# Decoding the down weights in wide tiles, and scaling the quantised weights turned

## What was changed

The 22 gate and up chunks are decoded as before. The 11 down chunks are read back as 16 rows with eight copies each, so that eight codes are handled at once: VectorE forms two features of 2048 words in place of four of 1024, and TensorE runs 16 matmuls in place of 32, each of which gives high and low halves in alternate rows. ScalarE copies these to a staging tile, and four DMAs for each pair of chunks bring the rows to their places in the down weights. In the quantised step ScalarE scales the turned weights, TensorE turns them to the natural layout in PSUM, and the maxima and the rounding read them there; the loads of the natural-layout weights, the spread row and the products on GpSimd and VectorE are gone. The rounding adds another constant, so that the integers lie in the low 16 bits, and the transposes after it move 16-bit words. `ORDER` is another one.

```diff
-RING = 12
-REPS = 5
+SLOTS = 3
 CODES = 4
-ROWS = 32
-QUARTERS = P // ROWS
-COPIES = P // ROWS
-GROUPS = LUT // COPIES
+R = 32
+QUARTERS = P // R
 PARTS = 2
-TABLE_WORDS = P + LUT + GROUPS * LUT * 5 // 4 + GROUPS // 2
+WIDE_FROM = 22
+ROWS = (32, 16)
+COPIES = tuple(P // rows for rows in ROWS)
+GROUPS = tuple(LUT // copies for copies in COPIES)
+GROUP_OF = (slice(0, GROUPS[0]), slice(GROUPS[0], GROUPS[0] + GROUPS[1]))
+UNIT = QUARTERS * DEC // 2
+UNITS = 6
+STAGES = 2
+TABLE_WORDS = P + LUT + sum(GROUPS) * LUT * 5 // 4 + sum(GROUPS) // 2
...
+        def weight_rows(t, part, s):
+            k = 2 * t
+            columns = chunk_columns(k)
             if k < GU_CHUNKS:
-                return (gate_up_h, gate_up_l)[part][:, k, 0:chunk_columns(k)], P
+                return (gate_up_h, gate_up_l)[part][P // 2 * s:P // 2 * s + P // 2, k:k + 2, 0:columns], P // 2, 2, columns
             o = k - GU_CHUNKS
-            return (down_h, down_l)[part][0:WIDTH[o], o, :], WIDTH[o]
+            n = min(2, OC - o)
+            rows = min(P // 2, WIDTH[o + n - 1] - P // 2 * s)
+            return (down_h, down_l)[part][P // 2 * s:P // 2 * s + rows, o:o + n, 0:columns], rows, n, columns
...
             def replicate(k):
                 sp.wait_ge(spilled[k % CODES], 16 * (k // CODES + 1))
-                if k >= REPS:
-                    sp.wait_ge(features_ready, GROUPS * (k - REPS + 1))
-                columns = QUARTERS * chunk_columns(k)
-                sp.dma_start(idx_rep[:, k % REPS, 0:columns // 2].bitcast(U8),
-                             idx_scr[k, 0:ROWS * columns].rearrange("(r n) -> r n", r=ROWS).unsqueeze(1).broadcast_to(
-                                 [ROWS, COPIES, columns])).then_inc(rep_in[k % REPS], 16)
+                before = copies_follow(k)
+                if before is not None:
+                    sp.wait_ge(features_ready, features_before(before + 1))
+                rows, copies = ROWS[wide(k)], COPIES[wide(k)]
+                columns = P // rows * chunk_columns(k)
+                at = UNIT * copy_units(k)[0]
+                sp.dma_start(idx_rep[:, at:at + columns // 2].bitcast(U8),
+                             idx_scr[k, 0:rows * columns].rearrange("(r n) -> r n", r=rows).unsqueeze(1).broadcast_to(
+                                 [rows, copies, columns])).then_inc(rep_in[k % UNITS], 16)
+
+            def merge(t):
+                for part in range(PARTS):
+                    sp.wait_ge(bank_out[part], min(2 * t + 2, CHUNKS))
+                if 2 * t == GU_CHUNKS:
+                    sp.wait_ge(qkv_ready, TILES)
+                for s in range(2):
+                    for part in range(PARTS):
+                        dst, rows, n, columns = weight_rows(t, part, s)
+                        sp.dma_start(dst, stage[part:min(P, part + 2 * rows):2, t % STAGES, s, 0:n, 0:columns]).then_inc(
+                            merged[(t - WIDE_FROM // 2) % STAGES], 16)
...
-                elif kind == "mul_w":
-
-                    r, t = m // TILES, m % TILES
-                    if t >= POOL_FROM[r]:
-                        cols, buf = (D, INT)[r], quant[b].operands[r][1]
-                        pool.wait_ge(row_ready, r + 1)
-                        pool.wait_ge((side_in, ctx_in)[r], 16)
-                        nc.gpsimd.tensor_tensor(buf[:, t, :], buf[:, t, :], quant[b].wrow[:, 0:cols], ALU.mult).then_inc(scaled_wp, 1)
...
-                    act.wait_ge((high_products, features_used)[m], b + 1)
-                    if b == GU_CHUNKS and m == 0:
-                        act.wait_ge(qkv_ready, TILES)
-                    dst, rows = weight_target(b, m)
-                    nc.scalar.activation(dst, cb[0:rows, m, 0:chunk_columns(b)], ACT.Copy).then_inc((weight_hi, weight_lo)[m], 1)
+                    act.wait_ge(bank_done[m], b + 1)
+                    columns = chunk_columns(b)
+                    if wide(b):
+                        v = b // 2 - WIDE_FROM // 2
+                        if v >= STAGES:
+                            wait_merged(act, b // 2 - STAGES)
+                        dst = stage[:, b // 2 % STAGES, m, b % 2, 0:columns]
+                    else:
+                        dst = (gate_up_h, gate_up_l)[m][:, b, 0:columns]
+                    nc.scalar.activation(dst, cb[:, m, 0:columns], ACT.Copy).then_inc(bank_out[m], 1)
...
-                elif kind == "factor_row":
-
-                    cols = (D, INT)[m]
-                    act.wait_ge(srow_ready, m + 1)
-                    nc.scalar.activation(quant[b].wrow[:, 0:cols], qb[:, 1, 0:cols], ACT.Copy).then_inc(row_ready, 1)
+                elif kind == "scale_w":
+
+                    r, k = m // KD, m % KD
+                    act.wait_ge(smooth_ready, r + 1)
+                    rows = quant[b].wT[r][:, k, :]
+                    nc.scalar.activation(rows, rows, ACT.Copy, scale=small[:, k:k + 1]).then_inc(scaled_w, 1)
                 elif kind in ("round_x", "round_w"):
 
                     i, r, t = ("round_x", "round_w").index(kind), m // TILES, m % TILES
                     buf = quant[b].operands[r][i][:, t, :]
                     act.wait_ge((inverse_x, inverse_w)[i], n)
-                    nc.scalar.activation(buf, buf, ACT.Copy, scale=small[:, 24 + 4 * i + t:25 + 4 * i + t],
-                                         bias=MAGIC).then_inc((rounded_x, rounded_w)[i], 1)
+                    if i and t == 0:
+                        act.wait_ge(wN_ready, TILES * (r + 1))
+                    nc.scalar.activation(buf, fb[:, t, 0:(D, INT)[r]] if i else buf, ACT.Copy, scale=small[:, 24 + 4 * i + t:25 + 4 * i + t],
+                                         bias=MAGIC + CENTRE).then_inc((rounded_x, rounded_w)[i], 1)
                 elif kind == "x_copy":
 
                     r, t = m // TILES, m % TILES
                     kd = (KD, KI)[r]
                     act.wait_ge(xqT_ready, n)
-                    nc.scalar.activation(quant[b].intsT[r][0][:, :, P * t:P * t + P], fb[:, t, 0:P * kd].rearrange(
-                        "p (k s) -> p k s", k=kd), ACT.Copy, bias=-MAGIC).then_inc(xqT_done, 1)
+                    nc.scalar.activation(quant[b].intsT[r][0][:, :, P * t:P * t + P], turned_ints(fb[:, t, :], kd),
+                                         ACT.Copy, bias=-float(CENTRE)).then_inc(xqT_done, 1)
...
-                    g = GROUPS * b + m
                     if m == 0:
-                        dve.wait_ge(rep_in[b % REPS], 16 * (b // REPS + 1))
-                    if b >= RING // GROUPS:
-                        dve.wait_ge(features_used, b - RING // GROUPS + 1)
-                    words = QUARTERS * chunk_columns(b) // 2
-                    V.tensor_scalar(features[:, g % RING, 0:words], idx_rep[:, b % REPS, 0:words], flip_sb[:, m:m + 1], None,
+                        dve.wait_ge(rep_in[b % UNITS], 16 * (b // UNITS + 1))
+                        if b >= SLOTS:
+                            dve.wait_ge(bank_done[1], b - SLOTS + 1)
+                    words = P // ROWS[wide(b)] * chunk_columns(b) // 2
+                    at = UNIT * copy_units(b)[0]
+                    g = GROUP_OF[wide(b)].start + m
+                    V.tensor_scalar(features[:, b % SLOTS, words * m:words * m + words], idx_rep[:, at:at + words], flip_sb[:, g:g + 1], None,
                                     ALU.bitwise_xor).then_inc(features_ready, 1)
...
-                elif kind == "mul_w":
-                    r, t = m // TILES, m % TILES
-                    if t < POOL_FROM[r]:
-                        cols, buf = (D, INT)[r], quant[b].operands[r][1]
-                        dve.wait_ge(row_ready, r + 1)
-                        dve.wait_ge((side_in, ctx_in)[r], 16)
-                        V.tensor_tensor(buf[:, t, :], buf[:, t, :], quant[b].wrow[:, 0:cols], ALU.mult).then_inc(scaled_w, 1)
                 elif kind in ("max_x", "max_w"):
 
                     i, r, t = ("max_x", "max_w").index(kind), m // TILES, m % TILES
-                    if i == 0:
-                        dve.wait_ge(scaled_x, n)
-                    elif t < POOL_FROM[r]:
-                        dve.wait_ge(scaled_w, vector_scaled(r, t))
-                    else:
-                        dve.wait_ge(scaled_wp, pool_scaled(r, t))
-                    V.tensor_reduce(small[:, 16 + 4 * i + t:17 + 4 * i + t], quant[b].operands[r][i][:, t, :], AX.X, ALU.max,
+                    dve.wait_ge((scaled_x, wN_ready)[i], n)
+                    rows = fb[:, t, 0:(D, INT)[r]] if i else quant[b].operands[r][0][:, t, :]
+                    V.tensor_reduce(small[:, 16 + 4 * i + t:17 + 4 * i + t], rows, AX.X, ALU.max,
                                     apply_absolute_value=True).then_inc((max_x, max_w)[i], 1)
...
             def decode(k, part):
-                columns = chunk_columns(k)
-                for g in range(GROUPS):
+                columns, slot = chunk_columns(k), features[:, k % SLOTS, :].bitcast(F8)
+                if k:
```

(136 more changed lines are left out.)

123 lines of the change are left out of this document (64 added, 59 removed), and 17 rows, old and new, of the table KINDS.

## What the kernel has to compute

```python
# x: (4, 512, 512), one decoder layer in three residual steps
x = x + attention(layernorm(x))                      # random-feature attention, 16 heads
x = x + smooth_quant(layernorm(x), side, ctx)        # int8 linears, below
x = x + ffn(layernorm(x))                            # table-decoded weights, below

def smooth_quant_linear(x, w):        # twice: w = side (512 x 512), then w = ctx (512 x 256)
    s = sqrt(max(amax_x, EPS) / max(amax_w, EPS))    # one factor per input column
    xs, ws = x / s, w * s
    x_scale = max(|xs| per row) / 127
    w_scale = max(|ws| per row) / 127
    return round(xs / x_scale) @ round(ws / w_scale).T * x_scale * w_scale.T
# between the two: silu(gate) * up

def ffn(x):                           # idx are int32 codes 0..15, lut has 16 values
    h = silu(x @ lut[gate_idx].T) * (x @ lut[up_idx].T)      # 1376 x 512 each
    return h @ lut[down_idx].T                               # 512 x 1376
```

## Where the time went without the edit

| what | before |
|---|---|
| time, median of 3 runs | 214.61 us (214.11 to 215.89) |
| time of the profiled execution | 214.06 us |
| span of the profiled core (the slowest) | 212.0 us |
| spans of the eight cores | 205.5 to 212.0 us |
| TensorE (PE) busy | 182.8 us, 86% |
| VectorE (DVE) busy | 146.2 us, 69% |
| ScalarE (ACT) busy | 112.6 us, 53% |
| GpSimd (POOL) busy | 50.7 us, 24% |
| DMA queue | 29.67 MB, 49.7% of the 16 engines' span |
| chain that ended last | PE 57%, DVE 16%, DMA 10%, ACT 8%, issue 6% |

### Profiler output for the unedited kernel

The page is one execution under the profiler, slowest core; times in us unless marked ns, Lnnn a source line. Parts: engine busy times, 40 slices in busy tenths (PEclk is TensorE's granted clock), DMA queues, the critical chain, the costliest instruction groups (busy, mean ns, idle before and its releaser), DMA issues.

```text
span 212.0 us, 5465 instructions; the slowest of 8 cores (205.5 to 212.0 us)
## 1 busy us (share of the span) xinstructions
PE 182.8 (86%) x2214; PEld 100.0 (47%) x2214; DVE 146.2 (69%) x351; ACT 112.6 (53%) x204; POOL 50.7 (24%) x51
## 2 busy tenths in 40 slices
PE   0169699999979994999799499999997999999993
PEld 0123254454644453344344155444443788768741
DVE  2988898899896993838899999699996211100202
ACT  2664837576984871531387677757776224230300
POOL 4201767583361000003124200015003013121300
PEclk9999799999999997699999969999999999999999
DMA  4999969979876879319966546100400000000002
GB/s 99 323 305 238 260 147 209 294 169 313 215 214 198 206 157 359 104 35 265 353 233 196 141 103 188 60 5 14 151 0 3 0 0 3 0 3 0 0 0 99
DMA packets 23892, 30.01 MB, mean 142 GB/s; under 512 B 6555, under 2 KB 12315, under 8 KB 23868
## 3 DMA queue, kind: packets, MB, share of 16 engines
q1 hardware_dynamic: 23868, 29.67, 49.7%
HBM read 26.49 MB, written 3.18 MB: 140 GB/s over the span
## 4 chain that ended last, share of the span: by engine, by line
PE 57%; DVE 16%; DMA 10%; ACT 8%; issue 6%; SPq 1%; POOL 0%; DVEq 0%; ACTq 0%
PE fb L1097 25%; PE cb L1108 13%; PE qb L1097 6%; DVE features L876 5%; DMA region<-ctxT 4%; DMA idx_scr<-idx_code 3%; DMA idx_raw<-idx 3%; PE fb L1173 2%; PE qb L1195 2%; PE qb L1184 2%; DVE home L1051 2%; DVE peaks L984 1%; ACT home L773 1%; PE fb L1236 1%; DVE small L1024 1%
## 5 line engine op out<-in xcount | busy, mean ns | idle before, releaser
L1108 PE MATMUL cb<-features,table 128*32 128x512 fp8e5 (+1 forms) x1056 | 64.4, 390 | 1.2 <-DVE features L876 1.2
L876 DVE TENSOR_SCALAR features<-idx_rep,table_sb 128x1024 uint16<-128x1024 uint16 (+1 forms) x132 | 55.5, 474 | 2.4 <-PE cb L1108 2.0
L1108 PEld LDWEIGHTS cb<-features,table 128*32 128x32 f16 x1056 | 25.2, 99 | 35.2 <-issue 5.9
L1097 PE MATMUL fb<-xnT,gate_up_h 128*128 128x256 f16 (+1 forms) x176 | 29.0, 273 | 0.4 <-DVE xnT L1071 0.4
L1097 PE MATMUL fb<-down,xnT 128*128 128x512 f16 x96 | 24.7, 420 | 4.2 <-DVE down L887 2.1
L1077 DVE TENSOR_TENSOR sil<-sil,fb 128x256 f32<-128x256 f32 (+1 forms) x11 | 4.6, 421 | 30.1 <-PE fb L1097 21.9
L1097 PE MATMUL fb<-xnT,gate_up_l 128*128 128x256 f16 (+1 forms) x88 | 24.0, 273 | 0.0
L700 ACT ACTIVATE idx_code<-idx_raw 128x512 uint8<-128x512 int32 (+1 forms) x33 | 19.5, 620 | 4.3 <-DMA idx_raw<-idx 2.8
L642 POOL TENSOR_TENSOR rn<-rn,mhalf 128x24 f32<-128x24 f32 x4 | 18.7, 4683 | 7.6 <-DVE rn L915 7.6
L1097 PEld LDWEIGHTS fb<-xnT,gate_up_h 128*128 128x128 f16 (+1 forms) x176 | 17.4, 100 | 3.4 <-DVE xnT L1071 0.9
L1097 PEld LDWEIGHTS fb<-down,xnT 128*128 128x128 f16 x96 | 10.0, 106 | 18.2 <-issue 9.4
(11 more groups left out here) (133 smaller groups left out, 262.3 us busy)
## 6 DMA issues: line engine op xcount, KB each, us to landing
idx_raw<-idx SPq DMA_DIRECT2D x31, 256.0 KB, 5.3
idx_rep<-idx_scr SPq DMA_DIRECT2D x31, 256.0 KB, 5.1
region<-wqkv SPq DMA_DIRECT2D x4, 512.0 KB, 9.6
idx_scr<-idx_code SPq DMA_DIRECT2D x31, 64.0 KB, 4.4
xa<-xperm SPq DMA_DIRECT2D x4, 256.0 KB, 6.0
home<-wo SPq DMA_DIRECT2D x1, 1024.0 KB, 11.2
home<-sideT SPq DMA_DIRECT2D x1, 1024.0 KB, 8.7
xa<-xnat SPq DMA_DIRECT2D x1, 1024.0 KB, 9.0
```

What stands on the lines that cost most here:

```text
L876: V.tensor_scalar(features[:, g % RING, 0:words], idx_rep[:, b % REPS, 0:words], flip_sb[:, m:m + 1], None, ALU.bitwise_xor).then_inc(feat ...
L1097: last = T.matmul(dst, a, b, start=start and n == 1, stop=stop and n == total)
L1108: last = T.matmul(cb[ROWS * q:ROWS * q + ROWS, part, 0:columns], table[:, part, g, :], slot[:, columns * q:columns * q + columns], start=g ...
```

## On the chip

Run time went up by 1.7%.

The change made the kernel slower: 218.85 us (median of 5 runs, 216.60 to 220.15) against 214.87 us before. The ratio is 1.0167, 95% interval 1.0117 to 1.0216. The profiled execution took 218.57 us. Medians and spreads here are of all runs, but ratios are of the runs alone in which no die of the chip showed a lowered TensorE clock, and for halved decoding only such runs are given.

A forecast was written before the change was run, and what follows sets the result against it. The prediction took VectorE and TensorE as nearly full together, with VectorE becoming the limit: 214.6 - 3.8 (features) - 1.5 (products that go) = 209.3 us, stated as 209.2, range 204.5 to 214.

The forecast's parts named there:

- Two full engines, so what VectorE saves comes through: From about 100 us to the final linears VectorE and TensorE are nearly full; VectorE becomes the limit, saving 3.8 and 1.5 us.
- the forecast prices: Busy time per step in the down chunks: 0.061 us for a matmul, 0.426 us for a feature of 1024 words.
- The chain of the quantised step hardly changes: Quantised step: three GpSimd products of 1.345 us each go; four ScalarE scalings and 16 turns, about 4.5 us together, replace them.
- Copies and merges fall off the path: Added copies and merges, some 5.6 MB against 1.5 MB of loads gone, fall where DMA share is 0.33 and 0.15.
- A feature of 2048 words: VectorE, down chunks: 0.68 us each, so a chunk falls from 1.70 to 1.36 us and 11 chunks save 3.8 us.
- The 44 turns that became 16-bit: TensorE: these turns give back some 3 us if they halve.
- The matmuls fell from 32 to 16 a chunk: TensorE, 11 down chunks: 16 fewer matmuls each at 0.061 us, so 10.7 us go.
- The price of an fp32 turn: TensorE: about 0.136 us each, so 24 new turns of scaled weights cost 3.3 us.
- The strongest way to the other side: ScalarE scaling and bank freeing, rows awaiting merges: 3 to 4 us per linear gives 217 us; slower by over 1%: 0.12.

## Review

### Why the prediction was wrong

The prediction was 209.2 us, a gain; the change lost 4 us, 218.85 against 214.87 us, ratio 1.0167 (1.0117 to 1.0216).

**The main cause.** The change comes with another order of steps, and it decodes 19 chunks of weights ahead of the attention output in place of 13. From the first q, k, v projection to the output projection TensorE was busy for 67.7 us and idle for 6.4; now it is busy for 77.6 and idle for 5.8 (medians of the cores). The output projection begins 14.7 us later (102.2 against 87.5 us), and six chunks at 1.84 us are 11.0 of that. Behind it the part up to the final linears is shorter by only 10.8 us (62.9 against 73.7). With the old code put into the new order the output projection came 15.2 us later, the part behind it was only 8.0 us shorter, and the kernel took 221.86 us against 214.39, ratio 1.0328 (1.0154 to 1.0501): the order alone costs about 7 us. Scaling the weights turned gives some 3 of them back: with the new quantised step in the new order and the decoding left narrow the kernel took 217.83 us, ratio 1.0184 (1.0102 to 1.0266; the two intervals overlap). TensorE's clock is not the cause of the late projection: up to it the granted clock was 0.97 before and after (medians).

Two things stay open. The remaining 3.7 of the 14.7 us are as much as the first projection begins late (3.9 us), but with the old first loads put back the output projection came no earlier. And the two halves of the change do not add up: all the new code in the old order took 230.76 us, and its trace has TensorE waiting 12 us at once behind a spill that was issued late and 7 us behind merges. So the new order is worse for the old code and better for the wide tiles; no run has the new code in an order that moves no chunk ahead and gives the wide tiles' copies and merges other places.

**The step that failed first: the order wasn't priced.** The prediction treated the change as one to instructions and put the order at nothing. The two kernels' `ORDER` strings give 13 and 19 decode steps ahead of the output projection; times 1.84 us, that is 11 us added ahead of it. A sum would have needed this term, and beside it how much of the 11 us comes back behind the projection: the runs gave 14.7 or 15.2 us ahead, and 8.0 back with the old code.

**"Two full engines, so what VectorE saves comes through."** This failed. VectorE was busy 17.87 of 20 us and TensorE 17.55, but much of that is filling beside a chain of dependent steps. With half of the down chunks' matmuls left out of the kernel before, it took 213.86 us; with half of the features left out too, 214.3 to 216.1 us, against 213.3 in the same set. Between the projection and the final linears 6 to 7 us of TensorE's busy time and 6.6 of VectorE's were gone (medians; the forecast prices made it 10.7 and 9.4), and nothing came through. The way from the spread of the factors to the first product stayed at 21.5 us, against 21.3. TensorE's clock fell along with its work, from 0.98 to 0.92, so that a part of the saving may have gone there. And with the wide tiles undone in the changed kernel it took 217.83 us, the same as the changed kernel within the intervals. The Trainium skill, "Perfetto Trace Analysis", section "Identifying the Most-Contended Engine", says to find the bottleneck engine by occupancy. Here the measurement decides otherwise: 89% of busy time on VectorE in that stretch did not make it the limit.

**"The chain of the quantised step hardly changes."** The forecast put it at half a us longer. The new quantised step alone in the old order took 216.31 us, ratio 1.0113 (1.0035 to 1.0191): some 2 us slower. What ended last on the chain there was not GpSimd's products but ScalarE's own queue. Rounding stood behind the packing of a later chunk, and that behind a spill of 5.0 us that had to land; the values that rounding needs were there 2 us earlier in the kernel before, and nearly 4 us earlier with the new step in the old order. In the changed kernel two packing steps still stand just ahead of the rounding (130.98 to 132.14 us, core 3), but no spill holds them. From the spread of the factors to the first product the medians of the cores are 21.3 us before, 15.7 with the old code in the new order, and 12.9 in the changed kernel: most of the gain is the order's.

**"Copies and merges fall off the path."** This failed too. The DMA share went from 0.33 to 0.64 between 120 and 140 us, and from 0.15 to 0.91 between 150 and 160; with the wide tiles undone in the same order it is 0.42 and 0.01 in the slowest core, so the copies of 512 KB and the merges make it. In the changed kernel VectorE waits for such a copy with the next step of the quantised linears (L1101) behind it (its timeline and the copy on the chain):

```profile
138.99 1.42 DVE L937 TENSOR_SCALAR features<-idx_rep,table_sb 128x2048 uint16<-128x2048 uint16 x2 [1.47 <-DMA idx_rep<-idx_scr]
142.15 0.75 DVE L937 TENSOR_SCALAR features<-idx_rep,table_sb 128x2048 uint16<-128x2048 uint16 x1 [1.74 <-DMA idx_rep<-idx_scr]
142.82 1.40 DVE L1101 SCALAR_TENSOR_TENSOR home<-fb,small,home 128x512 f32<-128x512 f32 x2
```

```profile
131.64 2.38 DMA idx_scr<-idx_code
134.02 8.10 DMA idx_rep<-idx_scr
142.12 0.03 issue
142.15 0.03 DVE features L937
```

These waits are a few us, and the net of the wide tiles in the new order is nil (218.85 us with them, 217.83 without); what they would have gained without the waits isn't shown.

**What was right, and what was mis-sized.** A feature of 2048 words took 0.72 us (0.68 forecast), so the down chunks' features cost VectorE 15.9 us in place of 44 x 0.426 = 18.7, 2.8 us less where 3.8 were forecast. The 44 turns that became 16-bit took 4.8 us of busy time in place of 7.8, the 3 us forecast. The matmuls fell from 32 to 16 a chunk, but a wide one costs 0.084 us of busy time in place of 0.061, so that TensorE lost 6.7 us there (21.5 to 14.8) and not 10.7. The price of an fp32 turn, 0.136 us, was read from a row that is the spread of the factors, not a turn; the new turns took 0.13 us all the same. The strongest way to the other side, waits on ScalarE and on merges at 217 us, came near the time and named waits that are in the trace (3.6 us of wide matmuls waiting for staging). But they are not what made the kernel slower: without staging and merges it took 217.83 us, and the old code in the new order 221.86.

### What to carry to other kernels

When a diff brings a new schedule, first count, for each engine, how much work stands ahead of each milestone in the old and in the new one, and price what crossed it, on both sides of the milestone; that is a term of the sum like any other. To learn whether a saving comes through, leave the work out of the old kernel with nothing added: if the time stays, something else sets it, here a chain of dependent steps, however full the engines look. Look at the granted clock too, as it may fall with the work. In a static order, look at what stands just behind each wait of a queue: a packing step that waits for a DMA holds up every later step of its engine, and a ring of buffers that becomes shorter moves all such waits.

### What the runs showed of the hardware that wasn't expected

Less TensorE work went with a lower clock. With half of the down chunks' matmuls and features left out, the granted clock between the projection and the final linears was 0.90 (core 0) and 0.92 (core 3), against 0.98 on both in the kernel before; a value between the levels of 1.2 and 2.4 GHz is a mean of both over the stretch. With all the new code in the old order the clock was 0.50, the lower level, in the 4 us after TensorE had been idle for 12 us, and 0.85 over that part; in the changed kernel it was 0.90 (core 3) and 0.96 (core 5) over it. The Trainium skill, "TensorE: Matmul & The Clock Gate", "What's actually happening", says that "the default state is throttled, and activity releases the throttle"; by that rule an engine that gets gaps also gets slower, and these traces agree. It is not the main cause of the loss: up to the output projection, where the time was lost, the clock was 0.97 in both kernels (medians), and with the old code in the new order the part behind it ran at 0.94 on core 3 and was still 7.5 us shorter than before (66.8 against 74.3 us).
